# A GNN message kernel: the preparation's second subtraction moves from VectorE to GpSimd

### What is the reference?

```python
w_m = (efeat @ W_msg + b_msg).reshape(E, 16, 16)    # E = 100000 edges, 16 features each
w_a = (efeat @ W_attn + b_attn).reshape(E, 16, 16)
h_src = feat[src][:, :, None]                       # 3125 nodes, 16 features
e1, e2 = w_m * h_src, w_a * h_src
seg_max = segment_max(e2, dst)                      # edges are sorted by dst
ex = exp(e2 - seg_max[dst])
attn = ex / segment_sum(ex, dst)[dst]
ft = segment_sum(e1 * attn, dst)
out = layernorm(x + ft.sum(axis=1))
```

### Which lines change?

GpSimd does `rest2(q - 1)` after its eight gathers for prep tile q, for q - 1 from 3 to 97; VectorE keeps the first three, which come ahead of the loop. ScalarE's `part3` waits on the same semaphore as before.

```diff
             pool.wait_ge(xs_stored, 16)
             gather_features(0)
...
+            def rest2(q):
+                if not PREP_FIRST - 1 <= q < PREPS:
+                    return
+                u, n = q % PREP_RING, prep_rows(q)
+                if q == PREP_FIRST - 1:
+                    pool.wait_ge(in_rest2, q)
+                pool.wait_ge(in_part2, q + 1)
+                second = split16[0:n, u, :, :].rearrange("p b (s k) -> p b s k", s=SLOTS)[:, :, :, 48:48 + FEAT]
+                r = in_rest[0:n, u, :, :].rearrange("p (b s) k -> p b s k", b=2)
+                nc.gpsimd.tensor_tensor(r, r, second, ALU.subtract).then_inc(in_rest2, 1)
+
...
-            for q in range(PREP_FIRST, PREPS):
+            for q in range(PREP_FIRST, PREPS + 1):
                 gather_features(q)
+                rest2(q - 1)
...
                 max_chunks(t + 1)
                 shift(t)
                 rest1(q)
-                rest2(q - 1)
```

### Where does the old version spend its time?

One profiled execution on the slowest core, in us unless ns is written; L12 is line 12 of the kernel. 1 busy time (PEld: TensorE's weight loads), 2 busy tenths in 40 slices (PEclk: granted clock), 3 DMA queues, 4 the chain that ended last, 5 costly groups with the idle time before them and its releaser, 6 DMA issues. The chain is left out here.

```text
span 1559.1 us, 21219 instructions
## 1 busy us (share of the span) xinstructions
PE 1303.1 (84%) x5761; PEld 677.3 (43%) x5761; DVE 1468.6 (94%) x1532; ACT 1037.3 (67%) x2091; POOL 995.7 (64%) x853
## 2 busy tenths in 40 slices
PE   3016999999999999999899999999999999999920
PEld 2003544444444444444444444444444455455410
DVE  8258999999999999999999999999999999999768
ACT  0015777777777777777677777777777767676445
POOL 6777777777777788888877777777788600000063
PEclk9556999999999999999999999999999999999955
DMA  2134444454444444444455444454444432232152
GB/s 57 21 79 113 124 127 121 130 137 126 130 121 128 131 126 128 125 120 127 114 139 129 130 128 121 129 136 125 127 125 125 125 104 89 85 102 77 55 156 68
DMA packets 174703, 177.85 MB, mean 114 GB/s; under 512 B 48076, under 2 KB 131499, under 8 KB 174586
## 3 DMA queue, kind: packets, MB, share of 16 engines
q1 hardware_dynamic: 142586, 159.41, 32.9%
q0 software_dynamic: 32000, 17.09, 8.8%
HBM read 87.51 MB, written 88.73 MB: 113 GB/s over the span
## 5 line engine op out<-in xcount | busy, mean ns | idle before, releaser
L559 POOL DMA_INDIRECT split<-x_parts,edge_src x784 | 920.0, 1174 | 270.6 <-issue 234.0
L900 PE MATMUL bank_sum<-em,row_onehot 128*128 128x512 f32 x1744 | 844.7, 597 | 0.8 <-ACT sum_rows L728 0.8
L1161 DVE TENSOR_TENSOR em<-bank_prod,h_rows 128x1024 f32<-128x1024 f32 x440 | 513.0, 1203 | 9.3 <-PE bank_prod L888 8.7
L900 PEld LDWEIGHTS bank_sum<-em,row_onehot 128*128 128x128 f32 x1744 | 313.4, 190 | 200.6 <-issue 163.5
L888 PE MATMUL bank_prod<-w_rows,partsT 100*128 100x512 bf16 x880 | 268.7, 387 | 1.2 <-DVE em L1161 1.2
L1179 DVE TENSOR_TENSOR em<-em 128x1024 f32<-128x1024 f32 x220 | 265.8, 1209 | 2.3 <-ACT em L687 2.3
L1204 DVE TENSOR_TENSOR em<-em,bank_max 128x2048 f32<-128x2048 f32 x110 | 250.0, 2273 | 3.5 <-ACT node_max L719 3.5
L687 ACT ACTIVATE em<-em 128x2048 f32<-128x2048 f32 x110 | 210.8, 1916 | 0.9 <-DVE em L1204 0.9
L728 ACT COPY sum_rows<-bank_sum 128x512 f32<-128x512 f32 x218 | 127.6, 585 | 105.9 <-PE bank_sum L900 105.9
L695 ACT CAST partsT<-bank_t 96x512 bf16<-96x512 f32 x220 | 117.2, 583 | 114.7 <-PE bank_t L857 114.3
L559 POOL DMA_INDIRECT rec<-sums,rec_from_i x4 | 4.0, 1001 | 249.8 <-DMA sums<-sum_rows 248.9
(11 more groups left out here) (208 smaller groups left out, 1193.3 us busy)
## 6 DMA issues: line engine op xcount, KB each, us to landing
sums<-sum_rows SPq DMA_DIRECT2D x110, 512.0 KB, 3.0
rec<-split_records SPq DMA_DIRECT2D x220, 144.0 KB
split_records<-split SPq DMA_DIRECT2D x97, 288.0 KB
mask<-tile_table SPq DMA_DIRECT2D x110, 192.0 KB, 3.3
split<-x_parts,edge_src POOLq DMA_INDIRECT x784
rel<-tile_table SPq DMA_DIRECT2D x110, 64.0 KB, 3.0
edge_feat<-in_features SPq DMA_DIRECT2D x97, 64.0 KB
flag<-tile_table SPq DMA_DIRECT2D x110, 2.0 KB
```

What stands on the lines that cost most here:

```text
L559: return nc.gpsimd.indirect_dma_start(out, None, src, bass.IndirectOffsetOnAxis(idx, 0))
L900: mm = nc.tensor.matmul(sums_bank(t, g)[:, :], row_onehot[:, t % RING, g, :], em[:, t % RING, s * GROUPS + g, :, :, :].rearrange("p i m o ...
L1161: V.tensor_tensor(em[:, v, 2 * j:2 * j + 2, :, :, :].rearrange("p s i m o -> p s i (m o)"), bank_prod[j % 2][:, :, :].rearrange("p s (i x) ...
```

### What were the times without the change?

| what | us |
|---|---|
| median of 3 runs (1556.86 to 1562.14) | 1558.97 |
| the profiled execution's span | 1559.1 |
| VectorE (DVE) busy | 1468.6 (94%) |
| TensorE (PE) busy | 1303.1 (84%) |
| ScalarE (ACT) busy | 1037.3 (67%) |
| GpSimd (POOL) busy | 995.7 (64%) |
| the 784 feature gathers of GpSimd | 920.0 |

### Did it help?

Slower: a run takes 0.57% more time than it did.

The changed kernel takes 1568.16 us (1567.79 to 1568.58, 4 runs) against 1559.4 us of the kernel before beside it; the ratio is 1.0057, with a 95% interval of 1.0043 to 1.0071. A gain of 15 us was forecast, and 9 us were lost.

A forecast was written before the change was run, and what follows sets the result against it. VectorE was taken to set the pace, at 12.24 us a period. Taking 0.20 us off 95 prep tiles saves 19 us, for 1540 us; with some stalls 1544 us, range 1537 to 1572.

The forecast's parts named there:

- the gain of 19 us: VectorE's moved subtraction: 0.20 us saved per period for 95 prep tiles, giving 1540 us if nothing else gives.
- VectorE sets the pace: From first tiles until preparation ends: VectorE busy throughout 560 to 720 us, period 12.24 us, falling to 12.04.
- an estimated 0.3 to 0.6 us: GpSimd's new subtraction, priced by no row: VectorE's 0.28 us at one to two times, issue mostly hidden.
- the good position: GpSimd's gathers against VectorE's SBUF-only operations: one gather per period drawn out to 1.96 us, not 4.35; eight take 11.0 us.
- GpSimd's sum: GpSimd's eight gathers plus new subtraction per period: 11.6 us against VectorE's 12.04, so all 19 us stay.
- GpSimd waits each period for the second cast: In the loop, this wait fixes gathers against VectorE, starting some 0.9 us behind that cast; most gain held likely.
- GpSimd has to finish one period earlier than before: GpSimd's gathers and subtraction must be over by ScalarE's third cast, about one period earlier, not by the tile's store.
- some stalls: ScalarE standing at its third cast, VectorE after it; allowed for in the 1544 us, against 1540 without.
- The strongest way to the other side: Slower case: bad position in about half the periods, 1.9 us x 45 less 19, about 1580 us; slower overall 0.28.
- the ring of buffers: In the slower case, claimed to take up part of GpSimd's lag; no size given.

The follow-up runs named there:

- the added spare subtraction: Kernel before, plus a 128 x 128 f32 subtraction on GpSimd behind each prep tile's gathers from the fifth on, for which nobody waits: 1559.31 us, ratio 1.0035.

### Why was the prediction wrong?

The main cause: the change saves its 0.20 us per period on VectorE, but GpSimd's subtraction stands inside VectorE's run of four operations on SBUF alone and draws one of them from 1.21 to 1.45 us in nearly every period. So the gain of 19 us is cancelled, and what is left is the opening of the main loop, where ScalarE's third cast waits for GpSimd, SyncE's store behind the cast holds up the table loads queued after it, and the first main tile comes 8.7 us late. Both parts were measured alone. With GpSimd's subtraction held until that run is over, and nothing else changed, the kernel took 1554.48 us in place of 1568.16, with a mean period of 12.13 us, most near 12.05, in place of 12.28. With GpSimd doing nine prep tiles and VectorE all later ones, it took 1567.93 us with periods of 12.26: the opening without the rest. The two add up: against a kernel in which nobody does the subtraction (1539.53 us) the change is 28.6 us slower, and 9.4 us of opening and 87 drawn-out operations of 0.23 us (20 us) make 29.4. The gathers alone don't draw VectorE's run out: with the subtraction left out, 158 gathers between 250 and 1200 us are themselves drawn out beside the run, and none of its operations is over 1.3 us.

Point by point:

- VectorE sets the pace, and the subtraction costs it 0.20 us per period, 19 us in all. Right: with the subtraction left out the period was 12.05 us and the time 1539.53 us, where 1540 had been worked out.
- GpSimd's subtraction at an estimated 0.3 to 0.6 us. Right in size: 0.44 us alone, 0.59 in the run. It was entered on one side only, as time of GpSimd. This is the first step that failed: the trace of before already showed gathers of 0.94 us drawn out to 1.96 and 4.35 by VectorE's run, so the two engines are in each other's way there, and that a GpSimd operation might hold VectorE up in turn was a term to put in, if only as a rival. The missing term is 0.24 us per period on the engine that sets the pace, more than the saving.
- In the good position GpSimd's sum is 11.6 us, under 12.04. Too low: it counts one drawn-out gather per period. After the change there were two in each, 1.96 and 1.76 us, and the sum came to 12.28.
- GpSimd waits each period for the second cast, and that ties it to the good position. Wrong, and the step on which the sign hung. In the changed kernel GpSimd's subtraction starts at 646.70 us, nearly ten microseconds after its second cast (one turn of ScalarE before the one at 649.41), so that wait does not hold it. By the timelines, what ties GpSimd to VectorE is the run itself: the gather in front of the subtraction is drawn out beside one operation of the run, and the subtraction follows beside the next, turn after turn. This was read and not tested alone. With GpSimd taking over only from prep tile 12 on, the gather in front stood beside the last product of the run and ended at 644.51 us, 0.3 us behind the run; that kernel took 1542.68 us with periods of 12.06.
- GpSimd has to finish one period earlier than before, and ScalarE would stand at its third cast, some stalls. The mechanism was right and its size off: about 4 us were allowed (1544 less 1540), and 15.8 us of waits were measured, all of them in the first turns, 9.4 us of them on the path. In the opening of the kernel before, the first two third casts of the loop come 3.4 us apart, and GpSimd needs 10 us for the eight gathers that stand in front of each subtraction. The average of a period was used where the loop had not yet its rhythm. With the subtraction between the fourth and the fifth gather the first main tile came 3.5 us late in place of 8.7.
- The strongest way to the other side, GpSimd falling back by 1.9 us per period for 1580 us. Its own sum, 1.9 x 45 less 19, comes to some 1625 us, and what the ring of buffers takes off was given no row. Not what happened: between 250 and 1200 us no gather of the changed kernel takes over 3 us, and GpSimd keeps up. The loss went through VectorE.

The Trainium skill, page "SBUF — State Buffer", section "Who interferes with whom", says that a VectorE instruction with two SBUF inputs contends with a GpSimd instruction that reads SBUF, and that the order of issue decides which of the two blocks. The trace agrees: the subtraction that comes while `max<-em` is under way takes 0.59 us in place of 0.44, and the `em<-em` product that comes behind it (two inputs in SBUF) 1.45 in place of 1.21; beside `em<-em,bank_max` (one input in PSUM), with GpSimd taking over from prep tile 12 on, neither is longer (0.44 and 2.28 us).

### What carries over to other kernels?

Work moved from VectorE to GpSimd was here not off VectorE's path while it lay beside a VectorE operation whose inputs are all in SBUF. Count its cost on both engines, and look at where it lies against them, not where it stands in its own program. If that place is left to chance, tie it with a wait on the last such operation, and hand work over only once the loop has its rhythm: here the move gave 16 us when it began at prep tile 12, and cost 9 when it began at prep tile 3. A change that adds a dependency between engines is to be priced in the opening too, where turns are short, and along what is queued behind the waiting step: here one queue carried the store that waited and the loads that the main loop needed.

### What was not expected of the hardware?

- Two positions of GpSimd against VectorE hold themselves for the whole loop with the same instructions per period: 12.06 us per period in one, 12.28 in the other. Neither moved in over 80 periods. In which one a kernel ends was not worked out beyond the cases run; the added spare subtraction, with ten runs from 1557.50 to 1579.64 us, may change between them from run to run.
- GpSimd's 128 x 128 subtraction takes 0.44 us against VectorE's 0.28, 1.6 times. The Trainium skill, page "GPSIMD Engine Reference", section "Key points", puts VectorE at about twice as fast on elementwise work; the records give somewhat less, and against the 0.20 us that the same subtraction costs VectorE from start to start, 0.44 is 2.2 times.
- A gather that comes up against the run can wait through several of its operations: in the kernel before, 25 of 622 gathers between 250 and 1200 us take over 4 us (24 of them 4.33 to 4.36), and in the changed kernel none does.
